# Expert mixture stage: routing weights spread by DRAM transfers and applied in PSUM instead of through a TensorE matmul

## The diff under test

The weights, transposed to 64 experts x 512 tokens (`cf`), are stored to DRAM once a tile and read back with each expert's row repeated on 64 partitions, four blocks (1 MB) at a time, into two alternating buffers (`share`). The spreading matmul and its operands (`pick`, `parts`, PSUM banks `PW`) are gone. VectorE multiplies the up half by the weights in its PSUM bank before the product with SiLU(gate). The up half has four PSUM banks instead of two, and TensorE runs three blocks ahead of the down projection instead of two. In the first tile ScalarE makes the high parts of the weights, VectorE only the low ones. The loads of weights, the loads of shares and the stores of the output are put in one order on the sync queue.

```diff
...
+    PER = 4
+    GROUPS = PAIRS // PER
+    AHEAD = 3
...
-        pick = m.sb("x_pick", [P, E, INTER], F32R)
+        share = [m.sb(f"x_share{i}", [P, PER, TOK]) for i in range(2)]
...
-        parts = [m.sb(f"x_parts{i}", [P, TOK], F32R) for i in range(2)]
...
-        hx = [m.sb(f"x_hx{i}", [P, TOK]) for i in range(2)]
...
-        P3 = [m.ps(f"xP3{i}", [P, TOK]) for i in range(2)]
-        PW = [m.ps(f"xPW{i}", [P, TOK]) for i in range(2)]
+        P3 = [m.ps(f"xP3{i}", [P, TOK]) for i in range(4)]
...
-            sp.dma_start(eye2[:, :], a["eye2"]).then_inc(s["gate_loaded"], 16)
-            for k in range(PIECES):
+
+            def weights(k):
                 for n in range(3):
                     if k > 0:
                         sp.wait_ge(s["w_split"], 3 * (k - 1) + n + 1)
                     sp.dma_start(raw[n][:, :], a[("x_w1", "x_w3", "x_w2")[n]][:, k * PIECE:(k + 1) * PIECE]
                                  ).then_inc(s[("up1_loaded", "up3_loaded", "down_loaded")[n]], 16)
 
-            with sp.Fori(0, TILES) as T:
+            def store_comb(T, i):
+                sp.wait_ge(s["comb_copied"], T + 1)
+                apart(sp)
+                sp.dma_start(comb_dram[i, :, :], cf[:, :]).then_inc(s["comb_stored"], 16)
+
+            def load_share(T, i, k):
+
+                if k == 0:
+                    sp.wait_ge(s["comb_stored"], 16 * (T + 1))
+                    apart(sp)
+                after(sp, "up_weighed", PAIRS * T + PER * (k - 1))
+                apart(sp)
+                for half in range(2):
+                    src = comb_dram[i, 2 * PER * k + half:2 * PER * (k + 1):2, :].partition_broadcast(INTER)
+                    sp.dma_start(share[k % 2][half * INTER:(half + 1) * INTER, :, :], src
+                                 ).then_inc(s[f"share_loaded{k % 2}"], 16)
+
+            def store_out(T):
                 sp.wait_ge(s["final_ready"], T + 1)
+                apart(sp)
                 sp.dma_start(out[:, bass.ds(T * SUB, SUB), :], R[:, bass.ds(T * SUB, SUB), :]).then_inc(s["stored"], 16)
+
+            def unit(T, i, has_next, has_prev):
+                for k in range(GROUPS):
+                    if k >= 2:
+                        load_share(T, i, k)
+                    if isinstance(T, int) and T == 0 and k + 2 < PIECES:
+                        weights(k + 2)
+                    if has_prev and k == 2:
+                        store_out(T - 1)
+                    if has_next and k == 6:
+                        store_comb(T + 1, 1 - i)
+                if has_next:
+                    load_share(T + 1, 1 - i, 0)
+                    load_share(T + 1, 1 - i, 1)
+
+            weights(0)
+            weights(1)
+            store_comb(0, 0)
+            load_share(0, 0, 0)
+            load_share(0, 0, 1)
+            drive(sp, lambda: None, unit, lambda: store_out(TILES - 1))
             sp.wait_ge(s["stored"], 16 * TILES)
...
                 g = CH * T + c
-                last = c - 2 if c >= 2 else CH - 2 + c
                 cols = slice(c * P, (c + 1) * P)
+                third = P3[(2 * i + c) % 4]
                 if isinstance(T, int) and T == 0:
                     pe.wait_ge(s["w_split"], 3 * (((c + 1) * P - 1) // PIECE + 1))
                 if c == 0:
                     pe.wait_ge(s["x_split"], T + 1)
-                    pe.wait_ge(s["parts_ready"], T + 1)
                 after(pe, "silu_done", g - 1)
                 apart(pe)
                 nc.tensor.matmul(P1[c % 2][:, :], w1h[:, cols], xh[i][:, :], start=True, stop=False)
                 nc.tensor.matmul(P1[c % 2][:, :], w1l[:, cols], xh[i][:, :], start=False, stop=False)
                 nc.tensor.matmul(P1[c % 2][:, :], w1h[:, cols], xl[i][:, :], start=False, stop=True
                                  ).then_inc(s["gate_half_done"], 1)
-                if last >= PAIRS:
-                    after(pe, "hidden_ready", g - 1)
-                else:
-                    after(pe, "product_done", (T if c >= 2 else T - 1) * PAIRS + last + 1)
+                after(pe, "hidden_ready", g - 3)
                 apart(pe)
-                nc.tensor.matmul(P3[c % 2][:, :], w3h[:, cols], xh[i][:, :], start=True, stop=False)
-                nc.tensor.matmul(P3[c % 2][:, :], w3l[:, cols], xh[i][:, :], start=False, stop=False)
-                mm = nc.tensor.matmul(P3[c % 2][:, :], w3h[:, cols], xl[i][:, :], start=False, stop=True)
-                if c < PAIRS:
-                    mm.then_inc(s["up_half_done"], 1)
-                    pk = pick[:, 2 * c:2 * c + 2, :].rearrange("p e i -> p (e i)")
-                    after(pe, "hidden_ready", g - 1)
-                    apart(pe)
-                    mm = nc.tensor.matmul(PW[c % 2][:, :], pk, parts[i][:, :], start=True, stop=True)
-                mm.then_inc(s["up_done"], 1)
+                nc.tensor.matmul(third[:, :], w3h[:, cols], xh[i][:, :], start=True, stop=False)
+                nc.tensor.matmul(third[:, :], w3l[:, cols], xh[i][:, :], start=False, stop=False)
+                nc.tensor.matmul(third[:, :], w3h[:, cols], xl[i][:, :], start=False, stop=True
+                                 ).then_inc(s["up_done"], 1)
...
                 gate_scores(0, 0)
                 gate_turn(0)
-                pe.wait_ge(s["pick_ready"], 1)
-                up(0, 0, 0)
-                up(0, 0, 1)
+                for c in range(AHEAD):
+                    up(0, 0, c)
 
             def unit(T, i, has_next, has_prev):
                 for c in range(CH):
-                    if c + 2 < CH:
-                        up(T, i, c + 2)
+                    if c + AHEAD < CH:
+                        up(T, i, c + AHEAD)
                     elif has_next:
-                        up(T + 1, 1 - i, c + 2 - CH)
+                        up(T + 1, 1 - i, c + AHEAD - CH)
                     down(T, c)
...
 
         @block.scalar
         def _(act):
-            act.wait_ge(s["gate_loaded"], 32)
-            nc.scalar.activation(pick[:, :, :], eye2[:, :].unsqueeze(2).to_broadcast([P, E, INTER]), ACT.Copy
-                                 ).then_inc(s["pick_ready"], 1)
-
...
             def gate_copy(T, i):
                 act.wait_ge(s["comb_turned"], T + 1)
-                after(act, "parts_ready", T)
+                after(act, "comb_stored", 16 * T)
+                apart(act)
                 nc.scalar.activation(cf[:, :], PX[0:E, :], ACT.Copy).then_inc(s["comb_copied"], 1)
+
+            def weights_high(k):
+
+                piece = slice(k * PIECE, (k + 1) * PIECE)
+                for n, (name, wh) in enumerate((("up1_loaded", w1h), ("up3_loaded", w3h), ("down_loaded", w2h))):
+                    act.wait_ge(s[name], 16 * (k + 1))
+                    nc.scalar.activation(wh[:, piece], raw[n][:, :], ACT.Copy).then_inc(s["w_high"], 1)
 
...
             def prologue():
                 gate_exp(0)
                 gate_copy(0, 0)
+                weights_high(0)
+                weights_high(1)
                 silu(0, 0)
...
                     hidden_high(T, c)
+                    if isinstance(T, int) and T == 0 and c % 4 == 1 and c // 4 + 2 < PIECES:
+                        weights_high(c // 4 + 2)
                     if has_next and c == 14:
...
-            def gate_split(T, i):
-
-                dve.wait_ge(s["comb_copied"], T + 1)
-                after(dve, "up_done", CH * (T - 1))
-                nc.vector.tensor_copy(parts[i][0:E, :], cf[:, :]).then_inc(s["gate_chain"], 1)
-                dve.wait_ge(s["gate_chain"], LINKS * T + 7)
-                nc.vector.tensor_tensor(parts[i][E:2 * E, :], cf[:, :], parts[i][0:E, :], ALU.subtract
-                                        ).then_inc(s["parts_ready"], 1)
...
             def split_piece(k):
 
                 piece = slice(k * PIECE, (k + 1) * PIECE)
-                for n, (name, wh, wl) in enumerate((("up1_loaded", w1h, w1l), ("up3_loaded", w3h, w3l),
-                                                    ("down_loaded", w2h, w2l))):
-                    dve.wait_ge(s[name], 16 * (k + 1))
-                    nc.vector.tensor_copy(wh[:, piece], raw[n][:, :]).then_inc(s["w_high"], 1)
+                for n, (wh, wl) in enumerate(((w1h, w1l), (w3h, w3l), (w2h, w2l))):
                     dve.wait_ge(s["w_high"], 3 * k + n + 1)
                     nc.vector.tensor_tensor(wl[:, piece], raw[n][:, :], wh[:, piece], ALU.subtract
                                             ).then_inc(s["w_split"], 1)
 
-            def product(T, c):
+            def weigh(T, i, c):
+                third = P3[(2 * i + c) % 4]
+                if c % PER == 0:
+                    k = c // PER
+                    dve.wait_ge(s[f"share_loaded{k % 2}"], 32 * (GROUPS // 2 * T + k // 2 + 1))
+                    apart(dve)
+                dve.wait_ge(s["up_done"], CH * T + c + 1)
+                nc.vector.tensor_tensor(third[:, :], third[:, :], share[c // PER % 2][:, c % PER, :], ALU.mult
```

(47 more changed lines are left out.)

## What the kernel has to compute

```python
scores = xf @ w_gate.T
top_vals, top_idx = jax.lax.top_k(scores, TOP_K)
expert_weights = jax.nn.softmax(top_vals, axis=-1)
comb = jnp.zeros(scores.shape, xf.dtype).at[jnp.arange(T)[:, None], top_idx].set(expert_weights)
x1 = jax.nn.silu(jnp.einsum('td,eid->tei', xf, w1))
x3 = jnp.einsum('td,eid->tei', xf, w3)
y = jnp.einsum('tei,eid->ted', x1 * x3, w2)
routed = jnp.einsum('ted,te->td', y, comb)
shared = jax.nn.silu(xf @ w_sg.T) * (xf @ w_su.T) @ w_sd.T
return (routed + shared).reshape(orig_shape)
```

## Baseline

| | value |
|---|---|
| time, median of 3 runs | 3593.43 us (3588.49 to 3608.21) |
| profiled execution | 3621.24 us, span 3619.4 us |
| TensorE matmuls busy | 3115.2 us (86%), 11767 instructions |
| VectorE busy | 2420.8 us (67%) |
| ScalarE busy | 1782.1 us (49%) |
| GpSimd busy | 1805.7 us (50%) |
| DMA | 175.45 MB, queue q1 14.7% of 16 engines' span |
| cast of a hidden block to its high part (x_hh, L2441), 272 of them | first starts at 2909.3 us, last at 3610.9 us, 625 ns each |
| low part of a hidden block (x_hl, L2302), GpSimd | 1292 ns each |
| high and low part of a weight piece (L2534, L2536), first tile only | 24 of each |

### Profiler output for the unedited kernel

The page is one execution under the profiler, slowest core; times in us unless marked ns, Lnnn a source line. Parts: engine busy times, 40 slices in busy tenths (PEclk is TensorE's granted clock), DMA queues, the critical chain, the costliest instruction groups (busy, mean ns, idle before and its releaser), DMA issues. The chain is left out here.

```text
span 3619.4 us, 43054 instructions
## 1 busy us (share of the span) xinstructions
PE 3115.2 (86%) x11767; PEld 1847.6 (51%) x11767; DVE 2420.8 (67%) x4127; ACT 1782.1 (49%) x3119; POOL 1805.7 (50%) x1418
## 2 busy tenths in 40 slices
PE   8788888278888888798688999799999779999999
PEld 3334344123333333333255555477777657777777
DVE  1588887569999999999833222356665486666665
ACT  0245555166656657566223444355555434544454
POOL 0588887247776777777620000032332235555555
PEclk9999999579999999999879999899999989999999
DMA  1000000011111111111014111143333120000000
GB/s 29 0 5 9 5 9 0 28 59 70 59 70 60 69 58 70 66 62 71 35 49 84 35 46 23 55 148 123 113 135 137 59 65 4 4 4 5 4 4 7
DMA packets 69510, 175.45 MB, mean 48 GB/s; under 512 B 5673, under 2 KB 43434, under 8 KB 56706
## 3 DMA queue, kind: packets, MB, share of 16 engines
q1 hardware_dynamic: 69378, 173.84, 14.7%
HBM read 137.51 MB, written 36.31 MB: 48 GB/s over the span
## 5 line engine op out<-in xcount | busy, mean ns | idle before, releaser
L774 POOL TENSOR_TENSOR hc<-hs,Cs 128x1024 f32<-128x1024 f32 x256 | 602.7, 2358 | 236.3 <-DVE hs L1190 227.7
L1190 DVE TENSOR_TENSOR_SCAN hs<-dA,dbx 128x1024 f32<-128x1024 f32 x256 | 584.1, 2282 | 19.3 <-DVE dbx L1184 2.9
L2302 POOL TENSOR_TENSOR x_hl<-x_hf,x_hh 128x512 fp32r<-128x512 f32 x272 | 351.3, 1292 | 357.8 <-ACT x_hh L2441 357.2
L1087 ACT ACTIVATE dA<-dl,negA 128x510 f32<-128x510 f32 x512 | 339.9, 712 | 376.1 <-DVE hs L1190 317.0
L895 PE MATMUL PY<-hc,ident 128*128 128x512 f32 x1024 | 509.1, 621 | 13.6 <-POOL hc L774 13.5
L2549 DVE TENSOR_TENSOR x_hx<-x_s,xP 128x512 f32<-128x512 f32 x256 | 175.7, 686 | 220.7 <-PE xP L2362 168.2
L1184 DVE TENSOR_TENSOR dbx<-du,dbx 128x1024 f32<-128x1024 f32 x256 | 308.9, 1207 | 12.3 <-PE dbx L887 7.4
L2434 ACT ACTIVATE x_s<-xP 128x512 f32<-128x512 f32 x272 | 162.2, 596 | 291.5 <-PE xP L2353 290.8
L895 PEld LDWEIGHTS PY<-hc,ident 128*128 128x128 f32 x1024 | 200.2, 197 | 192.1 <-issue 139.1
L1548 ACT ACTIVATE hb<-ePH,e_b 128x512 f32<-128x512 f32 x256 | 175.4, 688 | 224.1 <-PE ePH L1442 223.4
L887 PE MATMUL dbx<-rows,pick 96*128 96x512 bf16 x512 | 161.0, 397 | 137.2 <-DVE hs L1190 136.8
(11 more groups left out here) (307 smaller groups left out, 7339.9 us busy)
## 6 DMA issues: line engine op xcount, KB each, us to landing
Cs<-state_outputs SPq DMA_DIRECT2D x64, 1024.0 KB, 4.7
head_dots<-dots SPq DMA_DIRECT2D x32, 1024.0 KB, 4.4
by_head<-head_dots SPq DMA_DIRECT2D x32, 1024.0 KB, 4.8
wb<-token_weights SPq DMA_DIRECT2D x8, 2048.0 KB, 13.8
x_raw<-in_x_w SPq DMA_DIRECT2D x24, 272.0 KB, 2.9
w<-in_tok_w SPq DMA_DIRECT2D x16, 192.0 KB, 2.5
wb<-in_e_w SPq DMA_DIRECT2D x1, 2048.0 KB, 7.7
e_w<-in_e_w SPq DMA_DIRECT2D x1, 2048.0 KB, 12.1
```

The lines of the kernel that those rows point to most:

```text
L774: nc.gpsimd.tensor_tensor(hc[n % NHC][:, :, :], hs[n % NHS][:, :, :], Cs[k % 2][:, n % CG:n % CG + 1, :].to_broadcast([P, CH, TOK]), ALU.m ...
L1087: ins = nc.scalar.activation(dst[:, :, lo:lo + L - 1], src[:, :, lo:lo + L - 1], ACT.Exp, scale=negA[:, d, c, n:n + 1])
L1190: nc.vector.tensor_tensor_scan(order(d, hs[n % NHS][:, :, :]), order(d, dA[d][n % NDA][:, :, :]), order(d, dbx[n % 2][:, :, :]), 0.0, ALU. ...
L2302: nc.gpsimd.tensor_tensor(hl[c % 2][:, :], hf[c % 2][:, :], hh[c % 2][:, :], ALU.subtract).then_inc(s["hidden_split"], 1)
```

## Measured

Run time went down by 1.4%.

The changed kernel takes 3550.86 us (median of four runs, 3534.59 to 3560.11) against 3591.47 us before: 41 us or 1.1% faster by the medians. The ratio of the two kernels on record is 0.9862, 95% interval 0.9818 to 0.9906, a little lower than that of the medians. The forecast was 3495 us, 98 us faster.

What follows compares the result with a forecast made beforehand. TensorE was taken to limit the experts stage's steady flow, and VectorE its first tile. From 3593 us, 88 for seven tiles and 12 for moving 24 casts were subtracted, giving 3493; the prediction was 3495 us, range 3470 to 3530.

Steps and rivals of the forecast that it cites:

- Direction and the matmul: Experts stage: TensorE limits; removing the spreading matmul gives 7.3 us a tile; faster by over 0.5% at 0.94.
- a third block of lead hides TensorE's waits: Steady flow: a third block of lead should hide waits for the hidden block's low part (19.5 us in 400) and smaller ones.
- the 74 forecast: Tile after the change: 70.1 us of matmuls, some 2.7 of scoring and turning, 1.2 of waits left, taken as 74 us.
- the 100 that the forecast's terms add up to: Experts stage: 88 us from seven tiles and 12 us from moving the first tile's casts.
- the chain of one block: Weighing, product, cast and subtraction of a block take 3.3 us; three blocks of lead give over 6.
- The tile before: Experts stage before the change: 157 blocks in 400 us, 2.55 us each, 86.6 us a tile of 34 blocks.
- 12.6 forecast: Gain per tile in us: 7.3 from the spreading matmuls, the rest from waits hidden by the third block of lead.
- the count of matmuls: A tile needs 34 x 9 x 0.229 = 70.1 us and some 2.7 us of scoring and turning, 72.8 us.
- First tile: VectorE limits the first tile, 17.84 of 20 us busy; moving 24 casts to ScalarE should give about 12 us.
- The prologue: Start of the stage: the store and first load of the weights should hide behind the weight splits.
- The transfers in steady flow: 1 MB loads per four blocks should hide: refill time 8.5 us, similar loads landed in 4.7 us.

Runs made afterwards that it cites:

- second profile: The changed kernel run again, unedited: median 3536.62 us of ten runs against 3589.09 before, ratio 0.9872; stage 677.8 us.

## Review

### Why the prediction was wrong: right way, twice the size

The stage is the experts stage from its first load to the end. A tile's time is read from one copy of a finished sum to the next, and a middle tile is one of the six between the first and the last.

- **Direction and the matmul: right.** It held that TensorE limits the steady flow and that a routed block loses one matmul of 0.23 us, 7.3 us a tile. The 256 matmuls are gone (11511 instead of 11767), and a middle tile got 6.3 us shorter.
- **The step that failed: a third block of lead hides TensorE's waits.** The prediction put the waits of a tile at 1.2 us; 4.9 us were measured, against 4.1 us before. With what lies beside these waits a tile took 79.2 us instead of the 74 forecast, and over seven tiles that is 36 of the 44 us by which the stage's gain (55.7) fell short of the 100 that the forecast's terms add up to. The estimate looked at the chain of one block, 3.3 us of weighing, product, cast and subtraction, which three blocks do cover. But the waits are not made by that chain in even flow. They come mostly from bursts on ScalarE, which works in program order: 3.6 us of exponentials with two table loads in the middle of each tile, and at its edge the copy of the finished sum, which waits for the last down projection and holds the next SiLU back. The change gave four banks to the up half alone; the gate half kept two, so its matmul for block c+3 still waits for the SiLU of block c+1, two blocks back. Two blocks are 4.2 us now and were 4.6 with the tenth matmul in them, so the same bursts bite harder.
- **Shown, not argued:** with a SiLU in place of the exponential of the routing scores, so that ScalarE never changes its table, a middle tile went from 79.2 to 76.2 us; with the copy of the sum also moved behind the next SiLU and cast to 74.3 us, which is the 74 of the forecast. The whole then took 3507 us. With a lead of two and all else as changed, the waits were 6.4 us and the tile 81.7: the third block earns 2.5 us a tile, but of the 2.3 us of waits that the shorter block had opened it takes back only 1.5.
- **The main cause of the outcome.** A tile went from 85.5 to 79.2 us: 7.3 us of matmuls off TensorE, less 0.8 us of waits that grew (0.2 us are in neither). Six such tiles, 8.0 us in the last tile, 6.9 in the start and first tile, and 2.6 from one slow tile of the kernel before that is not shown to belong to the change, make the 55.7 us (53.2 in a second profile) by which the stage got shorter. The medians show it as 41 and 52 us.
- **The tile before was read too long.** It was put at 86.6 us, from 157 blocks in 400 us. The copies of the sums give 85.5 us. About half of the difference is the one tile of 88.1 that the window held; the rest is the rounding of whole blocks in a window with open ends, as 170 blocks in five tiles took 429.9 us, 2.53 each. This is 1.1 of the 6.3 us that a tile fell short, 12.6 forecast against 6.3; the waits are 3.7 (4.9 against 1.2). The other 1.5 lie beside the waits: 79.2 less 4.9 is 74.3, where the count of matmuls gave 72.8. Without the bursts a tile less its 1.0 us of waits takes 73.2, and with a lead of two, less its 6.4, 75.3. So in these kernels a tile with more waits loses more than their length in the rows. One part of it shows: around the wait of 1.22 us in the middle of a tile two matmuls start 1.62 us apart, which is 1.39 more than the usual 0.23.
- **First tile: the wrong cause.** The move of 24 weight casts from VectorE to ScalarE was to give 12 us, as VectorE was busy 17.84 us of 20. From the first cast of a hidden block to the first copy of a sum the time did fall by 11.9 us, 110.1 to 98.2. With the casts put back on VectorE it stayed at 99.0 us and the stage at 675.0 us. VectorE was busy 10.7 us less in the first tile with the casts moved, and waited 12.7 us for ScalarE to make them. The 11.9 us came from the rest of the change: with a lead of two blocks the stretch took 103.7 us, so 5.5 us go with the third block; the other 6.4 are about the size of the matmuls taken off (7.3), and no run takes them apart.
- **The prologue was taken as free.** The store and first load of the weights were to hide behind the splitting of the expert weights. The first product now needs the routing weights to go to DRAM and back: 3.8 us for the store and 7.5 us from the first issue of the loads to the first weighing. The first cast comes 25.9 us after the stage's first load, 20.9 before. With the spread loads cut to a sixteenth of their bytes it came 2.4 us earlier. So start and first tile together gained 6.9 us, not 12.
- **The transfers in steady flow: right.** The loads of the spread weights were to hide behind the work. The two 512 KB loads of a group land in 6.4 us each, VectorE waited for them once, 6.4 us in the prologue, and with a sixteenth of the bytes the stage took 674.2 us instead of 675.3.

### What to carry to other kernels

When work leaves the limiting engine, the waits behind it have to be worked out again for a shorter block: list which wait ends last, and which buffer it goes through, before counting a deeper lead as cover. Here the third block of lead came with deeper buffers for one of the two halves, and the other half, still two deep, began to wait. An in-order engine's rare bursts (a table change, a copy that waits for another engine) want to be weighed against that depth, and the place of one instruction can matter: moving the copy of the sum behind the next SiLU and cast was worth 1.9 us a tile here, a quarter of what the 32 matmuls cost. A busy share of 90% in a window is no proof that this engine sets its end: VectorE was busy 19.13 us of 20 in such a window, and the tile took only 0.8 us longer.

### What the runs showed of the hardware

**The start of the program scatters by 32 us, with the moment at which TensorE's clock rises.** The matmuls of the first convolution, which no kernel here changes, had a median of 1061 ns in some executions and of 593 in others. Rows of its matmul: the kernel before, then the changed one's second profile (ns min/median/max, first and last start in us).

```profile
L228 PE MATMUL PC<-xin,ew x112: 1057/1061/1219, 11.9 to 121.3; 80*128 80x512 f32 x112
```

```profile
L228 PE MATMUL PC<-xin,ew x112: 590/593/1219, 12.1 to 90.9; 80*128 80x512 f32 x112
```

The second profile shows both durations, with the change between them (12 to 55 us, then 57 to 92 us):

```profile
L228 PE MATMUL PC<-xin,ew x42: 1061/1061/1219, 12.1 to 52.4; 80*128 80x512 f32 x42
```

```profile
L228 PE MATMUL PC<-xin,ew x67: 590/591/595, 56.8 to 90.9; 80*128 80x512 f32 x67
```

The first record of the clock in this trace begins at 55.9 us, with 1.00; in the changed kernel's first profile it begins at 84.8 us, and the matmuls change over there; in the kernel before at 156.5 us, behind the last of them. Ahead of it the traces hold no record, and the 1.00 that the windows view prints for such a stretch is no measurement. But a matmul of the next part shows the two durations at recorded levels: in the second profile between 113 and 124 us, at 0.50 (1.2 GHz), and between 125 and 160 us, at 1.00 (2.4 GHz).

```profile
L256 PE MATMUL PH<-y,w x6: 1004/1061/1222, 118.9 to 123.3; 128*128 128x512 f32 x6
```

```profile
L256 PE MATMUL PH<-y,w x30: 592/592/592, 129.1 to 158.2; 128*128 128x512 f32 x30
```

The durations are the same two. So the matmuls of the first convolution ran at the lower level until the rise, and the start is long where the clock rises late. TensorE had been busy alike ahead of it, 19.87 us of 20 between 40 and 60 us in the kernel before and 19.60 in the other; why the rise came at another moment was not tried, and stays open. The second part of the program begins at 158.3 us in the one and at 126.4 in the other; the changed kernel's first profile has 139.4. This is most of what the two profiles differ by beyond their stages (77 us against 56). The ten times of the changed kernel lie in two groups, seven from 3530 to 3539 us and three from 3567 to 3575, about as far apart. Times of this kernel are best compared by the stage.

**VectorE's small operations stretch beside GpSimd.** The masking of the routing scores, four instructions of 128x64, took 302 ns each before and 721 now, between 3190 and 3534 us before and 3149 and 3466 us after:

```profile
L2504 DVE SCALAR_TENSOR_TENSOR x_mask<-x_ex,x_mask 128x64 f32<-128x64 f32 x16 | 4.0, 302 | 0.0
```

```profile
L2539 DVE SCALAR_TENSOR_TENSOR x_mask<-x_ex,x_mask 128x64 f32<-128x64 f32 x16 | 10.7, 721 | 0.0
```

One tile's in order of time (start, us), in the changed kernel:

```profile
3344.80 2.53 POOL L2340 TENSOR_TENSOR x_hl<-x_hf,x_hh 128x512 fp32r<-128x512 f32 x2 [3.51 <-ACT x_hh L2472]
...
3345.05 1.12 DVE L2539 SCALAR_TENSOR_TENSOR x_mask<-x_ex,x_mask 128x64 f32<-128x64 f32 x1
...
3346.10 1.31 DVE L2539 SCALAR_TENSOR_TENSOR x_mask<-x_ex,x_mask 128x64 f32<-128x64 f32 x1
...
3347.34 0.21 DVE L2539 SCALAR_TENSOR_TENSOR x_mask<-x_ex,x_mask 128x64 f32<-128x64 f32 x1
```

The first two end about when each of GpSimd's two subtractions ends, the last at 3347.33 us; the third, behind them, takes 0.21 us. The Trainium skill ("SBUF — State Buffer", section "SBUF: two separate sides") says that VectorE and GpSimd share a pair of ports by an exclusive lock that is held for a whole instruction; among the operations that take it are those of VectorE with two inputs in SBUF, against one of GpSimd that reads SBUF. The masking has two such inputs. The trace agrees with that in these rows; no run here tried it apart. Which operations are hit depends on where they fall: the comparison ahead of this one (128x256) went from 1289 to 748 ns in the same stretches.
